# A rest of GpSimd after each row transfer in the later steps of an edge sort

### What is the reference?

```python
h = jnp.maximum(_layernorm(x, axis=-1), 0.0)
x = x + _L0_gnn_ref(h, edge_index, W1, b1, W2, b2)
h = jnp.maximum(_layernorm(x, axis=-1), 0.0)
# second layer
h_proj = jnp.einsum('nd,rde->rne', h, relation_weight)
att = jnp.sum(h_proj[etype, src] * jnp.tanh(h_proj[etype, dst] + efeat), axis=-1)
...
a = att_exp / denom[dst]
h_nb = jax.ops.segment_sum(h[src] * a[:, None], dst, num_segments=N)
out = leaky_relu((h + h_nb) @ res_w1.T) + leaky_relu(h * h_nb @ res_w2.T)
```

### What was edited?

After each scatter from step 9 on (counted from 0), and after each gather that is issued from the end of step 8 on, GpSimd clears two numbers per partition and waits for that. The order of the transfers is as before.

```diff
+            def scatter_slowly(table, idx, of, bound, signal):
+                scatter(table, idx, of, bound, signal)
+                pool.memset(pause[:], 0.0).then_inc(consts, 1)
+                pool.wait_ge(consts, next(rests))
...
-                    gather(arena[:, t * D:(t + 1) * D], h_t, m_idx[:, t:t + 1], nbr_got[s % 3])
+                    (gather_slowly if s - 2 > PART_STEPS[1] else gather)(arena[:, t * D:(t + 1) * D], h_t, m_idx[:, t:t + 1],
+                                                                         nbr_got[s % 3])
...
-                    scatter(slot_t, slot_row[:, t:t + 1], perm[:, q, k, :], P * KS - 1, c_sent[q])
+                    (scatter_slowly if s > PART_STEPS[1] else scatter)(slot_t, slot_row[:, t:t + 1], perm[:, q, k, :],
+                                                                       P * KS - 1, c_sent[q])
```

### What did one profiled run look like?

One profiled execution on the slowest core, in us unless ns is written; L12 is line 12 of the kernel. 1 busy time (PEld: TensorE's weight loads), 2 busy tenths in 40 slices (PEclk: granted clock), 3 DMA queues, 4 the chain that ended last, 5 costly groups with the idle time before them and its releaser, 6 DMA issues.

```text
span 4791.9 us, 38670 instructions
## 1 busy us (share of the span) xinstructions
PE 1926.4 (40%) x10654; PEld 1539.2 (32%) x10654; DVE 2700.1 (56%) x5055; ACT 1355.4 (28%) x2808; POOL 2653.7 (55%) x2705
## 2 busy tenths in 40 slices
PE   6600028888856530000000013440444268776664
PEld 2200016667634320000000012430333156666554
DVE  9966807888889846767623213541444246544442
ACT  0011205565533311111100011101210121288774
POOL 8877770500068867777677654337334410087787
PEclk9955558999867765555555556665666679566665
DMA  6575727776534333333322233212421232022120
GB/s 228 217 243 163 237 45 223 213 219 205 191 118 125 114 85 111 115 115 115 83 70 71 58 87 104 61 36 79 115 64 47 90 108 63 28 62 62 54 62 27
DMA packets 353879, 540.59 MB, mean 113 GB/s; under 512 B 207936, under 2 KB 220074, under 8 KB 353670
## 3 DMA queue, kind: packets, MB, share of 16 engines
q1 hardware_dynamic: 271910, 438.60, 28.5%
q0 software_dynamic: 81760, 99.52, 8.8%
HBM read 271.64 MB, written 270.30 MB: 113 GB/s over the span
## 4 chain that ended last, share of the span: by engine, by line
POOL 28%; DVE 21%; issue 17%; another core or an unknown queue 13%; PE 11%; DMA 6%; ACT 3%; SPq 1%; POOLq 0%; DVEq 0%; ACTq 0%
POOL arena L1304 14%; POOL result L1299 7%; POOL work L1304 6%; DMA arena<-in_x 3%; DMA work<-slot_rows 3%; PE banks L1843 2%; PE banks L1824 2%; PE banks L1852 2%; DVE t_stat L544 1%; DVE arena L560 1%; DVE arena L546 1%; DVE t_stat L551 1%; PE banks L1716 1%; DVE tmp_b L751 1%
## 5 line engine op out<-in xcount | busy, mean ns | idle before, releaser
L1299 POOL DMA_INDIRECT slot_rows<-work,dsafe x392 | 394.7, 1007 | 603.6 <-ACT work L1566 442.7
L1299 POOL DMA_INDIRECT result<-work,outi x392 | 473.5, 1208 | 443.7 <-DVE work L1007 321.6
L1304 POOL DMA_INDIRECT arena<-input_and_place_by_node,src_i x252 | 295.8, 1174 | 473.6 <-DVE arena L678 394.6
L1304 POOL DMA_INDIRECT arena<-g_by_node_and_edge,m_idx x392 | 437.8, 1117 | 121.2 <-issue 119.2
L1304 POOL DMA_INDIRECT work<-in_x,dsafe x392 | 434.7, 1109 | 124.5 <-issue 91.6
L1304 POOL DMA_INDIRECT arena<-h_by_node_and_edge,m_idx x392 | 388.8, 992 | 119.5 <-issue 119.5
L603 DVE SCALAR_TENSOR_TENSOR work<-work 128x1024 f32<-128x1024 f32 (+1 forms) x77 | 116.7, 1516 | 316.0 <-ACT work L1625 132.2
L1810 PE MATMUL banks<-ident,work 128*128 128x128 f32 x520 | 109.8, 349 | 450.8 <-DMA work<-slot_rows 316.0
L1304 POOL DMA_INDIRECT work<-input_and_place_by_node,src_i x140 | 171.4, 1224 | 193.2 <-issue 183.4
L1702 PE MATMUL banks<-ident,arena 128*128 128x128 f32 x392 | 69.8, 307 | 496.2 <-DMA arena<-in_x 440.8
L1843 PE MATMUL banks<-pos,ident 112*128 112x128 f32 (+1 forms) x784 | 179.1, 365 | 216.2 <-DVE spare L898 136.2
(11 more groups left out here) (329 smaller groups left out, 6459.1 us busy)
## 6 DMA issues: line engine op xcount, KB each, us to landing
slot_rows<-work SPq DMA_DIRECT2D x60, 832.0 KB
work<-slot_rows SPq DMA_DIRECT2D x130, 384.0 KB
arena<-in_x SPq DMA_DIRECT2D x96, 512.0 KB
input_and_place_by_node<-arena SPq DMA_DIRECT2D x49, 528.0 KB
arena<-input_and_place_by_node SPq DMA_DIRECT2D x49, 512.0 KB
g_by_node_and_edge<-arena SPq DMA_DIRECT2D x49, 512.0 KB
h_by_node_and_edge<-arena SPq DMA_DIRECT2D x49, 512.0 KB
arena<-x_of_destination SPq DMA_DIRECT2D x56, 448.0 KB
```

Of the source, the lines that this page charges most:

```text
L1299: pool.indirect_dma_start(out=table[:, :], out_offset=bass.IndirectOffsetOnAxis(ap=idx, axis=0), in_=of, in_offset=None, bounds_check=boun ...
L1304: pool.indirect_dma_start(out=to, out_offset=None, in_=table[:, :], in_offset=bass.IndirectOffsetOnAxis(ap=idx, axis=0)).then_inc(signal, 16)
```

### How long did it take before?

| | |
|---|---|
| median of three runs | 4790.0 us |
| profiled execution, its time | 4793.66 us |
| its span | 4791.9 us |
| busy GpSimd (POOL) | 2653.7 us, 55% |
| busy VectorE (DVE) | 2700.1 us, 56% |
| busy TensorE (PE) | 1926.4 us, 40% |
| scatters to the slots, 392 of them | 394.7 us, 1007 ns each |
| gathers of neighbours' rows, 392 of them | 388.8 us, 992 ns each |

### What did the forecast say?

GpSimd was taken to bound the stretch: 28 x 1.45 = 41 us per step, 46 with hand-over, over 19 steps 870 against about 1000 us. That 130, with earlier scores 140, gave 4790 - 140 = 4650 us, range 4480 to 4815.

### Did it help?

Faster: a run takes 5.0% less time than it did.

Ten runs of the changed kernel have a median of 4560.43 us (4538.66 to 4584.8), ten of the kernel before beside them 4795.05 us; the ratio is 0.9501, 95% interval 0.9473 to 0.953. The change makes the kernel 5% faster, about 235 us.

A forecast was written before the change was run, and what follows sets the result against it.

The forecast's parts named there:

- The main cause: From about 2870 to 3870 us, VectorE's four "remote" waits, 384 us, fall inside GpSimd's bursts; rests let most signals through.
- the unbroken run of transfers: GpSimd's transfers, one every 1.28 us, hold up TensorE's signals: a spread ended at 3119.25 us, taken at 3126.72.
- The sign that the prediction took for its mechanism: In an early stretch, transfers with a rest follow each other every 1.45 us and VectorE hardly waited.
- its floor, 19 steps of 46 us: GpSimd's bound on the changed stretch: 870 us, where it now takes about 1000.
- a rest at 0.17 us: 504 rests after scatters and gathers add 86 us of GpSimd time, fitting into its 442.7 us of waiting.
- 5 us of hand-over: Per step of the changed stretch, some 5 us on top of 41 us of GpSimd transfers, making 46.
- the 384 us of waits: VectorE's four waits under "remote" in the changed stretch: 162.9 + 79.0 + 74.5 + 67.9 us.
- The way to slower: Signals stay held while transfers flow; rests stretch GpSimd's bursts by 86 us, to about 4876 us; chance of slower 0.20.

The follow-up runs named there:

- The kernel with 1.40 us on average: Five small GpSimd writes that it does not stop for after each scatter from step 9 on, gathers unchanged, against the kernel before: 4692.42 us, ratio 0.983.
- that with 1.59 us: Eighteen small unwaited GpSimd writes after each gather issued from the end of step 8 on, scatters unchanged, against the kernel before: 4587.78 us, ratio 0.9606.

### Why was the prediction right, and which steps of it were not?

**The main cause, forecast and shown.** VectorE waited long for TensorE's products while GpSimd sent its indirect transfers fast; once the transfers leave more slowly, most of this goes. From the first scatter of step 9 to the last scatter, VectorE's waits for products (before steps that take what TensorE computed, without the three at the start of a new part's scores) fell from 471 to 199 us, all of its waits together from 665 to 444 us, and the stretch itself from 1092.6 to 870.2 us. That is 222.4 of the 227.2 us by which the span shrank. The whole kernel went from 4795.05 to 4560.43 us (ratio 0.9501, 0.9473 to 0.953). GpSimd's waits for the copy that hangs on VectorE fell from 442.7 to 51.8 us.

**It is the pace, not the rest.** The prediction said that the unbroken run of transfers holds up TensorE's signals and that a rest lets them through. That reading of the mechanism failed. With rests after the gathers alone, which move them only from 1.25 to 1.34 us apart, the kernel took 4761.57 us, as without (1.0002). With a write after each transfer that GpSimd does not stop for, and the spacing within a burst as before, it took 4770.0 us (0.9991). With eighteen such writes after each scatter, which bring 2.04 us from scatter to scatter with hardly a stop, it took 4568.33 us (0.9573), as with rests after the scatters alone (4567.05 us, 0.9601). And it is not only the scatters: with the eighteen writes after the gathers alone, 1.72 us apart, and the scatters at 1.29, it took 4587.78 us (0.9606).

The sign that the prediction took for its mechanism was a poor one. In an early stretch transfers with rests left every 1.45 us and VectorE hardly waited there. But VectorE is ahead of TensorE in that stretch: it computes without a break from 96 to 116 us, and TensorE waits for it in the timeline of the kernel before, so nothing could be learned there of TensorE's hand-over to VectorE.

```profile
101.48 5.09 PE L1683 MATMUL banks<-arena 128*128 128x392 f16 x28 [1.78 <-DVE arena L498]
```

**What the waiting looks like.** It builds up. In the kernel before, VectorE's mean wait before a step that takes a product was 0.9 us while the first seven of a step's 28 transfers left, then 1.5, 3.8 and 6.6 us in the second, third and fourth seven, and 0.7 us after the burst. One stop after each seventh transfer left the kernel at 4745.36 us (0.9944). Rows of a third of the width at the same pace left it at 4780.58 us (1.0001), so the bytes of the scatters do not make it.

**What is held up, and what is not.** GpSimd does not block VectorE as such: all of VectorE's waits in the stretch stand before the steps that take TensorE's products and before one that takes loaded rows, none before its other work. Nor is every signal late. In the kernel before, VectorE ends a step at 3117.97 us, and the matmuls that wait for it start 0.06 us later, at 3118.03; so it is in all 43 such waits of the stretch, within bursts and outside.

```profile
3117.49 0.48 DVE L898 TENSOR_SCALAR spare<-banks,lane_no 128x256 f32<-128x256 f32 x1 [3.46 <-remote]
```

GpSimd's own small writes come back as fast in the middle of a burst as in the changed kernel (a gap of 0.78 us before a scatter and 0.27 before a gather in both). It is what TensorE hands over that comes late, and not to VectorE alone: ScalarE's waits for TensorE's transposes, those over 25 us left out, fell from 108 to 59 us.

**The mis-sized terms.** The forecast was 4650 us, 140 us less; the gain was 235. I had taken the stretch for about 1000 us and its floor, 19 steps of 46 us, for 870. But step 9 starts at 2773 us and not at 2870, and the stretch had been 1092.6 us: that is the difference. That the floor came out at 870.2 us is luck, since its parts were wrong. I priced a rest at 0.17 us and added 5 us of hand-over to each step. Measured, a rest costs 0.59 us before a scatter (1.29 to 1.88 apart) and 0.09 before a gather (1.25 to 1.34), about 266 x 0.59 + 238 x 0.09 = 178 us in place of 86, and the hand-over all but vanished: from the first scatter of step 9 to that of step 25 a step takes 48.1 us (62.4 before), and its 28 transfers at their mean spacings 14 x (1.95 + 1.46) = 47.7 us. GpSimd is now the limit of this stretch.

The dear rest is also what made the gain so large. At 0.17 us each, transfers would have been 1.45 us apart. The kernel with 1.40 us on average gained 1.7%, that with 1.59 us 3.9%; in between, 1.45 us would have gained some 2.3%, about 110 us, an estimate by interpolation. And the 384 us of waits that the prediction set out from were not all to be won: 101 us of them were two waits for the start of a part's scores, which took 95 us after.

**The way to slower** was that signals stay held however the transfers are spaced, 4876 us. It fell with the waits.

**A rival that does not carry it.** TensorE's granted clock in this stretch rose on average from 0.63 to 0.71. But over the whole kernel the same 10654 matmuls were busy for 1926.4 us and are for 1893.2, their weight loads for 1539.2 and 1504.7: even if all of these 68 us were on the path, they would not make 222.

**Open.** Whether the product itself or its signal comes late is not settled. The page "Perfetto Trace Analysis" of the Trainium skill says, under "Tensor Engine Instruction (MATMUL, LD_WEIGHTS)", that the end of a matmul in a profile is worked out from its size, and that its semaphore goes out only when the memory of the results has confirmed the write. No run here shows either step: of a product that ended at 3119.25 us by its record and was taken at 3126.72 us, the trace shows only that VectorE was idle for 5.62 us of that time. What fills up between GpSimd's transfers and TensorE's hand-over was not found. Nor is it settled what the rests after the gathers add beside those after the scatters: 4560.43 us with both and 4567.05 us without them, but against different runs of the kernel before (0.9501 and 0.9601).

### What carries over to other kernels?

When an engine waits for products that ended long ago by the record, look at what GpSimd issues at that time: indirect transfers every 1.3 us held up TensorE's hand-overs here, and with 1.6 us on average over a step most of that was gone. The pace can be set with rests or with small unwaited writes, after either kind of transfer; it pays as long as GpSimd has idle time to give. Judge a rest by the spacing it makes from start to start, not by its own length. And compare waits over the same work and under all of their labels: "remote" fell from 384 to 30.5 us here, the waits that it stood for only from 471 to 199.

### What did the runs show that I had not expected?

- The same rest has two prices, set by the transfer that follows it: 0.59 us before a scatter, 0.09 us before a gather. Between the last gather of a step and the next scatter it takes the price of a scatter, between the last scatter and the next gather that of a gather (gaps of 0.82 and 0.27 us after the write). A GpSimd write that nothing waits for hides in the gap of 0.30 us between two transfers, and each write from the sixth to the eighteenth adds 0.05 us (1.39 to 2.04 us apart).
- The own span of a scatter, 0.98 us, is the same at 1.29 and at 1.88 us apart, so a table of durations does not show the pace. The Trainium skill's "Perfetto Trace Analysis", under "GPSIMD Engine Instruction", says to time GpSimd by the spacing of starts rather than by the reported duration; the trace agrees.
- The effect has a memory of several transfers and is shared by both kinds: slowing only the gathers to 1.72 us apart won nearly as much as slowing only the scatters.
